# Toeplitz copies of a depthwise convolution divided between VectorE and ScalarE

## What was changed

ScalarE makes the last of the four groups of Toeplitz copies, in four instructions (one for each part of the pack, 32x384) instead of one of 32x1536, and signals with a semaphore of its own, for which TensorE and the filter fetch now also wait. It builds pack k+2 just after it has evicted and stored pack k. VectorE makes three groups. The fetches of the result are asked one pack later (at positions 7 and 10 of a tile's packs, counted from its first, instead of 6 and 9); the first half of the last tile goes out at pack 30. The bias split leaves the stretch ahead of the logits, and its three pieces go to packs 6, 7 and 8 of the first convolution, with the space of W1f as scratch.

```diff
-Y_FIRST, Y_SECOND = PPT - 2, PPT + 1
+Y_FIRST, Y_SECOND = PPT - 1, PPT + 2
+DVE_GROUPS = GC - 1
+BIAS_AT = (6, 7, 8)
...
# sync, fetch_filters; the same two waits in tensor, for pack c
-                        sp.wait_ge(toep_ready, (i * PACKS + (n - R_RING + 1) * PAIR) * GC)
+                        sp.wait_ge(toep_ready, (i * PACKS + (n - R_RING + 1) * PAIR) * DVE_GROUPS)
+                        apart(sp)
+                        sp.wait_ge(toep_act, i * PACKS + (n - R_RING + 1) * PAIR)
...
# scalar
+                def build(k):
+                    n = k // PAIR
+                    if k == 0:
+                        act.wait_ge(raw_first, (i + 1) * 2 * GC * 16)
+                        apart(act)
+                    elif k == 1 or k % PAIR == 0:
+                        per_image, used = uses(R_RING, n, PAIRS)
+                        act.wait_ge(raw_in[n % R_RING], (i * per_image + used + 1) * 2 * GC * 16)
+                        apart(act)
+                    if k < T_RING:
+                        act.wait_ge(t_zeroed, i * 2 + k + 1)
+                        apart(act)
+                    home, rp, r_at = raw_slot(k)
+                    into, tp, t_at = toeplitz(k)
+                    g = GC - 1
+                    for p in range(PACK):
+                        last = act.activation(
+                            bass.AP(into, g * PHASES * tp + t_at + g * SH + p * TOEP,
+                                    [[tp, PHASES], [ROWS * GC * SH, 2 * FB], [GC * SH, ROWS], [1, SH]]),
+                            bass.AP(home, g * PHASES * rp + r_at + p * RROW,
+                                    [[rp, PHASES], [SH, 2 * FB], [2 * SROW, ROWS], [1, SH]]), ACT.Copy)
+                    last.then_inc(toep_act, 1)
...
+                for k in range(T_RING):
+                    build(k)
                 for k in range(PACKS):
...
                     act.dma_start(bass.AP(YD, k * PC * HW, [[PIX, P], [P * PIX, PACK], [1, PIX]]),
                                   YS[:, s, :].rearrange("p (g n) -> p g n", g=PACK)).then_inc(y_out[s], 16)
-                    if tile_at(k, Y_FIRST) is not None:
+                    if k + T_RING < PACKS:
+                        build(k + T_RING)
+                    if k == PACKS - 2:
+                        act.wait_ge(x1_added, (i + 1) * CT * ADDS)
+                        fetch_y(CT - 1, 0, Y_HALF, range(GC))
+                    if tile_at(k, Y_FIRST) is not None and k < PACKS - 1:
...
# vector
-            def split_bias():
-                left = XS[:, 3 * 2 * C:3 * 2 * C + 2 * QKV].bitcast(F32)
-                h = F0[:, :, :].rearrange("p t k -> p (t k)")[:, 0:QKV // 2].bitcast(F16)
+            def split_bias(p):
+                left, h = W1f[:, 0, :], W1f[:, 1, :].bitcast(F16)[:, 0:QKV]
...
-                split_bias()
                 for j in range(4):
                     logits(0, j)
...
-                    for g in range(GC):
+                    for g in range(DVE_GROUPS):
                         v.tensor_copy(
...
                     build(k)
                     t, n = divmod(k, PPT)
+                    if i == 0 and k in BIAS_AT:
+                        split_bias(BIAS_AT.index(k))
```

More of the change, by code:

```diff
@@ L348, in conv_attention_program @@
         last_stored = sem("last_stored")
-        toep_ready = sem("toep_ready")
+        toep_ready, toep_act = sem("toep_ready"), sem("toep_act")
         pack_done = sem("pack_done")
@@ L1179, in split_image @@
                 logits(i, 3)
-            def split_bias():
-                left = XS[:, 3 * 2 * C:3 * 2 * C + 2 * QKV].bitcast(F32)
-                h = F0[:, :, :].rearrange("p t k -> p (t k)")[:, 0:QKV // 2].bitcast(F16)
[L1185 to L1191, removed]
+            def split_bias(p):
+                left, h = W1f[:, 0, :], W1f[:, 1, :].bitcast(F16)[:, 0:QKV]
+                row = slice(32 * p, 32 * p + 1)
+                if p == 0:
+                    ch.after(v.tensor_scalar(left, B1[:, :], W_SCALE, None, ALU.mult))
+                ch.after(v.tensor_copy(h, left))
+                ch.step(v.tensor_copy(B1P[row, :], h[row, :]))
+                ch.after(v.tensor_tensor(left, left, h, ALU.subtract))
+                if p == PIECES - 1:
+                    v.sem_inc(b1_split, 1)
             def first_image():
@@ L1635, in image @@
                         pe.wait_ge(ys_ready, (c - B_RING + 1) * PACK)
-                    pe.wait_ge(toep_ready, (c + 1) * GC)
+                    pe.wait_ge(toep_ready, (c + 1) * DVE_GROUPS)
+                    apart(pe)
+                    pe.wait_ge(toep_act, c + 1)
                     home, tp, t_at = toeplitz(k)
```

## What the kernel has to compute

```python
# layer 0, x normalized in 32 groups
key = softmax(einsum('bchw,oc->bohw', x, K_w) + K_b, over pixels)      # 49 maps
filters = einsum('bcn,bnk->bck', x, key).reshape(b, c, 7, 7)
filters = conv1_w @ relu(layernorm(conv0_w @ filters + conv0_b) * ln_w + ln_b) + conv1_b
out = conv_general_dilated(x_r, filters, padding=3, feature_group_count=b * c)
x = x + out
# layer 1, x normalized in 32 groups; n = pixels, m = k = 128
A  = WA @ xf + bA
Bm = softmax(WB @ xf + bB, axis=1)
Vm = softmax(WV @ xf + bV, axis=1)
gd = einsum('bmn,bkn->bmk', A, Bm)
Z  = einsum('bmk,bkn->bmn', gd, Vm)
x  = x + WR @ Z + bR
```

## The kernel as it stood

| | |
|---|---|
| median of 3 runs | 878.39 us (870.93 to 878.59) |
| the profiled execution | 866.34 us, span 864.6 us |
| PE, DVE, ACT, POOL busy | 72%, 71%, 44%, 31% of the span |
| L1648 matmuls reading TW: busy; idle before; of it behind DVE L1334 | 152.3; 64.5; 32.0 us |
| L1648 matmuls reading N: busy; idle before; of it behind DVE L1334 | 139.2; 18.7; 16.9 us |
| L839 ACT ACTIVATE (normalizing), 96 | 73.1 us, 805 ns each |
| share of the chain that ended last | DVE 34%, PE 32%, DMA 10%, ACT 10% |

### Profiler output for the unedited kernel

One profiled execution on the slowest core, in us unless ns is written; L12 is line 12 of the kernel. 1 busy time (PEld: TensorE's weight loads), 2 busy tenths in 40 slices (PEclk: granted clock), 3 DMA queues, 4 the chain that ended last, 5 costly groups with the idle time before them and its releaser, 6 DMA issues.

```text
span 864.6 us, 19880 instructions; the slowest of 8 cores (852.2 to 864.6 us)
## 1 busy us (share of the span) xinstructions
PE 624.1 (72%) x8068; PEld 517.0 (60%) x8068; DVE 612.2 (71%) x1059; ACT 378.9 (44%) x881; POOL 266.2 (31%) x224
## 2 busy tenths in 40 slices
PE   0323384678776896969988677299877687959988
PEld 0223284678776895537643467199876687537643
DVE  5777856444866978889968764555685969887457
ACT  1874352122213356477688654022212355658520
POOL 3658505000303121753257502300201321644210
PEclk9986587699898898989989879599998899979999
DMA  8825212698979594849339996399969495100027
GB/s 279 292 110 218 108 42 62 176 244 186 253 194 213 134 240 113 299 147 329 127 105 298 321 315 224 82 255 206 280 173 250 124 228 141 56 0 2 1 96 293
DMA packets 133628, 155.99 MB, mean 180 GB/s; under 512 B 42912, under 2 KB 108960, under 8 KB 127904
## 3 DMA queue, kind: packets, MB, share of 16 engines
q1 hardware_dynamic: 90752, 122.47, 47.0%
q10 hardware_dynamic: 42784, 32.24, 14.8%
HBM read 83.37 MB, written 71.30 MB: 179 GB/s over the span
## 4 chain that ended last, share of the span: by engine, by line
DVE 34%; PE 32%; DMA 10%; ACT 10%; issue 6%; SPq 4%; ACTq 2%; POOL 2%; DVEq 0%; POOLq 0%
PE bank L1648 10%; PE bank L1674 9%; DVE X L1345 6%; DVE TW L1334 5%; DMA XS<-normalized 4%; DVE N L1334 4%; DVE ST L1162 4%; PE bank L1747 4%; ACT N L870 4%; DVE N L1119 3%; SPq L546 3%; PE bank L1573 3%; DMA convolved<-YS 2%; PE bank L1592 2%; DVE N L1131 2%
## 5 line engine op out<-in xcount | busy, mean ns | idle before, releaser
L1648 PE MATMUL bank<-XS,TW 128*128 128x120 f16 (+1 forms) x2304 | 152.3, 234 | 64.5 <-DVE TW L1334 32.0
L1648 PEld LDWEIGHTS bank<-XS,TW 128*128 128x128 f16 x2304 | 147.6, 106 | 67.7 <-issue 41.5
L958 ACT ACTIVATE YS<-bank,SCM 128x128 f32<-128x128 f32 x256 | 72.7, 366 | 226.6 <-PE bank L1648 161.2
L1648 PE MATMUL bank<-XS,N 128*128 128x120 f16 (+1 forms) x2304 | 139.2, 223 | 18.7 <-DVE N L1334 16.9
L1674 PE MATMUL bank<-N 128*128 128x384 f16 x768 | 146.0, 339 | 7.2 <-ACT XS L987 5.6
L1648 PEld LDWEIGHTS bank<-XS,N 128*128 128x128 f16 x2304 | 135.0, 100 | 20.2 <-issue 19.3
L1674 PEld LDWEIGHTS bank<-N 128*128 128x128 f16 x768 | 77.4, 101 | 55.5 <-issue 9.1
L720 POOL TENSOR_TENSOR X<-X,YN 128x1024 f32<-128x1024 f32 x8 | 25.9, 3255 | 231.4 <-DMA YN<-convolved 231.4
L1334 DVE COPY TW<-RAW 32x1536 f16<-32x1536 f16 x88 | 52.0, 591 | 57.3 <-PE bank L1648 41.2
L839 ACT ACTIVATE N<-X,NRM 128x512 f32<-128x512 f32 (+1 forms) x96 | 73.1, 805 | 31.1 <-issue 10.1
L1334 DVE COPY N<-RAW 32x1536 f16<-32x1536 f16 x88 | 66.7, 758 | 23.9 <-PE bank L1648 20.5
(11 more groups left out here) (157 smaller groups left out, 1027.1 us busy)
## 6 DMA issues: line engine op xcount, KB each, us to landing
XS<-normalized SPq DMA_DIRECT2D x64, 288.0 KB, 5.7
X<-x SPq DMA_DIRECT2D x16, 1024.0 KB, 16.2
convolved<-YS ACTq DMA_DIRECT2D x64, 256.0 KB, 5.1
YN<-convolved ACTq DMA_DIRECT2D x56, 256.0 KB
RAW<-filters SPq DMA_DIRECT2D x160, 60.0 KB, 4.2
normalized<-N SPq DMA_DIRECT2D x4, 2304.0 KB, 8.8
normalized<-N SPq DMA_DIRECT2D x8, 1152.0 KB, 16.8
layer<-X SPq DMA_DIRECT2D x4, 2048.0 KB, 14.0
```

Of the source, the lines that this page charges most:

```text
L958: act.activation(YS[:, s, at], bank[k % B_RING][:, at], ACT.Copy, scale=SCM[:, n:n + 1]).then_inc(ys_ready, 1)
L1648: mm = pe.matmul(o, lhs, rhs, start=(n == 0 and wl == 0 and xl == 0), stop=(n == len(blocks) - 1 and wl == 1))
```

## On the chip

Run time went up by 3.2%.

The changed kernel took 902.42 us (median of 4 runs, 896.21 to 908.49), the kernel before 875.08 us beside it: a ratio of 1.032, 95% interval 1.026 to 1.038. That is some 27 us slower. The forecast was slower too, but by about 10 us (from 878 to 888 us), so its sum was much too small, and its terms turn out worse than its total.

The account below looks back on a forecast made before the run. It took TensorE to idle about 49 us behind VectorE's copies, and ScalarE to have nothing spare in some packs once it copies. Sum: 878 - 12 (gain) + 22 (cost) = 888 us, range 862 to 906.

Parts of the forecast that it names:

- the later fetch at 5 us an image: Convolution's second result fetch, a pack later: some 3 us more at one tile or two of each image, 5 us an image.
- ScalarE's copies at 11 us an image: Convolution: four added ScalarE copies a pack, about 1.9 us, leave ScalarE nothing spare in some packs; charged 11 us an image.
- 8 us saved on VectorE: Convolution: one VectorE copy in four removed, 0.58 us a pack, counting in perhaps seven packs an image, about 8 us.
- the forecast's 3.6 us of ScalarE a pack: Convolution: ScalarE's copies, eviction and store issue together, claimed as 3.6 us of a 4.04 us pack period.
- the shorter lead of TensorE over ScalarE: Convolution: TensorE may run two packs ahead of ScalarE instead of four, so ScalarE's 26.8 us of store waits reach it.
- The bias split moved away from the logits: First image's logits: three pieces of about 1.27 us and a scaling leave, 4.4 us gained; fits spare time in packs 6 to 8.
- 22 us of cost: Both images: ScalarE's copies and later fetch, about 2 x 16 = 32 us, less what hides in input-transfer waits.
- 12 us of gain: Whole kernel: about 8 us from fewer VectorE copies and 4.4 us from the bias split, about 12 us.
- The way to the other side: ScalarE's copies fall into its own waits and VectorE packs shorten fully: 12 to 16 us back, 864 us; faster by over 1%: 0.28.

## Review

### Why the prediction was too low

**The cause of the loss is the second fetch of the convolution's result, asked one pack (about 4.2 us) later.** With the second fetch alone put back, the changed kernel goes from 902.4 to 857.7 us. With both fetches made later in the kernel before, and nothing else changed, that goes from 872.3 to 910.5 us, some 40 us. In the changed kernel VectorE waits 60.5 us for the landings (0.2 us before, and 9.4 us with the second fetch put back), six times in all, and TensorE stands behind the copies that VectorE makes after them: 117.1 us idle ahead of the convolution's matmuls against 83.2 before. That VectorE's place in its own program is the link shows in the kernel with the late fetches and the adds of the result a pack later too: 878.4 us, 24 us less.

**Direction: right.** Slower was forecast, and the measured 902.4 us lies within the range of 862 to 906, but the forecast change was 10 us and the measured one 27, and three of its terms were off.

**The step that failed: the later fetch at 5 us an image.** The forecast saw that the second fetch had landed just as VectorE wanted it, 10.2 us after its issue, and then charged about 3 us at one or two tiles. The runs show some 40 us for two images, 20 each. Having seen a transfer with no margin, the forecast should have followed the order of VectorE's program: landing, adds (6.4 us), copies slowed by GpSimd's adds (4.3 us at the first place, 6.0 at the second), and only then TensorE, which has one pack of its own to bridge it. In the changed kernel's trace that chain is 11 to 13 us from the landing to the next pack at the first two tiles of each image. The forecast's 3 us a place are also less than one pack of 4.2 us, and the margin shrank by more than a pack. At the first tile of the first image the fetch was issued from 214.4 us on and VectorE came to the adds at 224.6, 10.2 us later; in the changed kernel it was issued from 203.6 on and VectorE came at 204.6, 1.0 us later. Of the 9.2 us lost, 4.2 are the pack itself, and the other 5 us are those that pack 10 had lasted longer before: TensorE waited 3.1 us for its input and then took 5.75 us for that pack, and in the changed kernel it did not wait and took 4.2. A margin measured across a stall is lost with the stall. VectorE's longest wait was 15.8 us.

Nor was the cost confined to the place without margin. At the second tile, in the kernel before, the data had landed when GpSimd began its adds, and VectorE came to its own 9.3 us later:

```profile
272.36 6.03 POOL L720 TENSOR_TENSOR X<-X,YN 128x1024 f32<-128x1024 f32 x2 [40.44 <-DMA YN<-convolved]
272.38 9.28 DVE L1334 COPY N<-RAW 32x1536 f16<-32x1536 f16 x4
281.69 3.93 DVE L1345 TENSOR_TENSOR X<-X,YN 128x1024 f32<-128x1024 f32 x2
```

VectorE was late there because its four copies took 9.28 us beside GpSimd's adds, where four take 2.30 alone. In the changed kernel its three took 1.72 us, and it then waited 9.1 us for the fetch at this place. Against the kernel with the second fetch alone put back, the changed kernel was only 1.0 us behind at pack 14 of the first image, and 18.8 us behind at pack 31: the loss builds up at the second and third tile.

**ScalarE's copies at 11 us an image, against 8 us saved on VectorE: in the runs the two cancel.** The size of a copy was right: 0.51 us each, 1.75 us for four, where 1.9 was estimated (the forecast's 3.6 us of ScalarE a pack is 3.4 by its own terms: 1.9, 1.14 and 0.4). But with ScalarE's copies, the moved bias and the early fetches the kernel took 862.5 us, and with the moved bias alone 862.9 us, so that moving the copies changed nothing within the intervals of about 1%. TensorE does wait for ScalarE's copies, 25.3 + 8.4 = 33.7 us in all, where the forecast charged 2 x 11 = 22, and waits less behind VectorE's: 21.2 + 7.9 = 29.1 us instead of 35.8 + 18.3 = 54.1 in the kernel with only the bias moved, 25.0 us less where the forecast credited 8. What the shorter lead of TensorE over ScalarE costs by itself no run shows; ScalarE's own waits for its stores ahead of evictions fell from 50.7 us in the kernel before to 24.3.

**The bias split moved away from the logits, credited with 4.4 us: it gives 9 us.** The move alone took the kernel before from 872.3 to 862.9 us. The split had taken 10.2 us, as its first instructions ran beside GpSimd's conversion of the weights, a copy of 1x384 in 4.00 us that takes 0.25 elsewhere. The forecast read the last piece, where GpSimd had ended, and multiplied. The Trainium skill, page "SBUF — State Buffer", section "Who interferes with whom", says that a VectorE copy in a two-port mode and a GpSimd instruction exclude each other and that the one issued later blocks fully; this trace agrees, as GpSimd's add began 0.17 us ahead of the copy and both ended within about 0.1 us of each other.

So the terms add up: 40 for the fetch, 0 for the copies, 9 given back by the bias make 31 us, and 27 were measured. The forecast's total of 22 us of cost, copies and fetch together less what hides, and 12 us of gain came out of three errors, of which two partly cancelled: too much for the copies, and far too little for the fetch. That its total lay on the right side, and 902.4 within its range, owes much to that. The way to the other side that it named, 864 us with ScalarE's copies falling into its waits, is about what the kernel takes once both fetches are put back (862.5 us), though that gain comes from the bias.

### What to carry to other kernels

Before a transfer is asked later, find who waits for it and what stands behind that wait in the same engine's program. Here the fetch fed an engine that also builds the next operands: asking it one pack of 4.2 us later cost 20 us in each image, with three such waits, while moving the consumer one pack later too took back 24 of 40 us. A margin read in the old trace is only worth what set it: one was a stall of TensorE, another was slow copies beside GpSimd, and both were gone in the new kernel. And price an instruction by what ran beside it at its own place, not by another instance of it, above all where VectorE copies next to GpSimd. In a change of several parts, take each part out alone: one constant here hid 9 us of gain from another part.

### What the runs showed of the hardware

The fetch of 4 x 256 KB, issued while input, filters and stores also move, landed at 216.1, 9.4 us after the last issue had ended and 12.5 after the first began, where a store of 256 KB lands in 5.0 us in the median. DMA is full ahead of this landing (a share of 1.03), at half in the 11 us behind it (0.52) and empty after that. From the list of DMA issues and the windows of the changed kernel (us, then busy time of PE, PEld, DVE, ACT, POOL, then granted clock, DMA share, GB/s):

```profile
convolved<-YS ACTq DMA_DIRECT2D x64, 256.0 KB, 5.0
...
205.00:216.00 11.00, 9.72 (x144) 9.55 (x144) 0.00 (x0) 5.90 (x17) 0.00 (x0) 0.85 1.03 299
216.00:227.00 11.00, 0.04 (x1) 0.07 (x2) 10.81 (x6) 2.90 (x8) 8.89 (x2) 0.61 0.52 123
...
227.00:233.00 6.00, 6.00 (x64) 6.00 (x65) 5.91 (x11) 0.00 (x0) 0.00 (x0) 0.57 0.00 0
234.00:238.00 4.00, 4.00 (x72) 4.00 (x70) 1.95 (x4) 2.85 (x10) 0.00 (x0) 1.00 0.54 94
```

The same windows show TensorE's clock. After 12 us without matmuls it works on pack 14 at a mean granted clock of 0.57, near the lower level of 1.2 GHz, and that pack takes 6.66 us; at 1.00 (2.4 GHz), from 234 on, a pack takes 4.20. The Trainium skill, page "TensorE: Matmul & The Clock Gate", Part 1, describes the lower level as the state of an idle array, which activity lifts; the trace agrees. This adds about 2.5 us to a long stall, but the kernel before has slow packs after stalls too (on core 7, 6.88 us after 4.02 idle), so it is a small part of the loss: with both fetches late in the kernel before, TensorE's busy time in the convolutions grew by only 1.4 us. In the changed kernel it grew by 11.9 us on the slowest core and fell by 4.5 us on core 5, which did not have the stretch at 0.81; why some cores had that stretch, the runs do not show.
